# A state-space block with a mixture of experts: the short convolution done by TensorE instead of VectorE, a ReLU done by ScalarE, and a new order table

## The chip, the cores and the metric

One core of a Trainium2 chip runs the whole program in one launch. The metric is device time in microseconds (us), the median over runs of the same kernel. All data is float32.

## What is computed

The input is 4 images of 128 channels and 1024 tokens. Per image: a layer norm over channels; the 128 channels are cut into 4 groups of 32, and each group goes through the same "mamba" block; its result is normed, passes a small MLP, a skip, an output projection and a SiLU, and is added to the image. A mixture of 8 experts (top 2, hidden size 512) follows, computed densely. Cut to what the change touches:

```python
def mamba(x, W_in, W_conv, b_conv, W_xproj, W_dt, b_dt, A_log, D_par, W_outp):
    xz = x @ W_in.T
    xc, z = (xz[..., :DI], xz[..., DI:])
    xt = jnp.transpose(xc, (0, 2, 1))
    xt = lax.conv_general_dilated(xt, W_conv, (1,), [(KC - 1, 0)], feature_group_count=DI)
    xc = jax.nn.silu(jnp.transpose(xt + b_conv[None, :, None], (0, 2, 1)))
    x_dbl = xc @ W_xproj.T
    dt = jax.nn.softplus(x_dbl[..., :RK] @ W_dt.T + b_dt)
    ...
    ...  # scan: h = a * h + b over the tokens, y = sum over 16 states of h * c
    ...
    return y @ W_outp.T
```

The convolution is depthwise (each of the 64 inner channels by itself) and causal, with 4 taps (KC = 4).

## The kernel before, in words

**Units.** The work is cut into 8 units: 4 images, each in two halves of 512 tokens (T = 512). Four groups of 64 inner channels make two pairs of 128 partitions (pair 0, pair 1). For each unit the same list of named steps is run, with these stages:

- front: `mean`, `xc`, `sq`, `var`, `lnv`, `rs`, `xr`, `xn` norm the unit (`xn` is the normed tile). Then for each pair `wx` (TensorE, x part of the input projection, into the PSUM bank G0), `xev` (ScalarE copies G0 into the tile XC, which has 3 more columns in front, the halo), `conv` (VectorE, four taps into `cv`, and a halo copy or clear), `th` (ScalarE tanh), `xs` (VectorE, the SiLU's product), `xp`, `bc` (the B and C rows of 16 states, which SyncE writes to DRAM as `rows`), `dt`, `ab`, `ex`, `ln`, `w`, `mx`, `c`, `dtt` (the softplus: `mx` is max(v, 0) on VectorE from G0), `wz`, `tz`, `zs` (the gate). All of these share the one PSUM bank G0, one after another.
- scan: 32 tiles, one for each pair and state. `a`i on ScalarE, `b`i and `h`i (the scan instruction) on VectorE, `k`i keeps the last column for the second half, `g`i multiplies by C (24 of 32 on GpSimd, 8 on VectorE), `y`i adds up on GpSimd. SyncE loads `B`i and `C`i from `rows`, each broadcast to 128 partitions, into rings of 8 tiles.
- after it: `yz`, `wo`, `yc`, ... `Wo`, `x1`, `tn`, `lg`, `top`, `gate` (norms, MLP, router), then the experts: `up`i (TensorE, into one of two PSUM banks PU), `gl`i (ScalarE GELU into `hm`), `dn` (TensorE), `cb` (VectorE), `turn`, `out`, `store`.

**Order.** The table `TABLE` gives each step of each engine a number. The number modulo PERIOD = 32 is its place in a round, the number divided by 32 the window: in round r an engine runs the steps of window w for unit r - w. There are 5 windows, so 12 rounds for 8 units, and in the full rounds the front of one unit, the scan of the one before, and the experts of older ones lie beside each other. Each engine runs its steps strictly in that order and waits on semaphores for what it needs; SyncE's DMA queue does too, so a DMA that waits holds all DMAs behind it. A step is "name'window": the number of a step has no unit of time, only the order counts.

**ScalarE's tables.** `load_set` issues a table load wherever the set that a step needs (exp and ln, or gelu and tanh) differs from the one in place. Copy, Identity, Abs and Relu need none.

The steps that the change and the prediction touch are `front_step` of each engine, `step` of SyncE, the setup of VectorE, and the table. The waits of the convolution, for instance:

```python
for k in reversed(range(KC)):
    src = XC[:, q, pair, k:k + T]
    if k == KC - 1:
        ins = nc.vector.tensor_scalar(cv[:, :], src, cwh[:, k:k + 1], cwh[:, KC:KC + 1], ALU.mult, ALU.add)
    else:
        dve.wait_ge(*made(un, f"conv{pair}_{KC - 2 - k}"))
        ins = nc.vector.scalar_tensor_tensor(cv[:, :], src, cwh[:, k:k + 1], cv[:, :], ALU.mult, ALU.add)
```

Of the kernel before, what the change touches and what calls it, by code (L numbers as in the profile page):

```python
# [42 lines left out]
for _name, _width in (("onesC", P), ("ones32", P), ("ident", P), ("winx", P), ("winz", P), ("wxp", 4 * NS), ("wdlT", P),  # L43
                      ("wdt", P), ("woutT", PAIRS * P), ("cen32", P), ("fc1", P), ("fc2", G * P), ("Wo", P), ("Wg", E), ("b2", P),
                      ("tri", E * E)):
    MAT[_name] = (sum(w for _, w in MAT.values()), _width)
# [30 lines left out]
        dn3q2:104.761 up18:105.993 up19:106.037 dn3q3:106.118 up20:107.049 up21:107.342 dn4q0:107.488 dn4q1:108.445
        dn4q2:108.878 up22:110.638 up23:110.98 dn4q3:111.609 up24:111.634 up25:111.816 dn5q0:112.296 up26:112.471
        dn5q1:113.134 up27:113.583 dn5q2:113.733 dn5q3:113.861 up28:114.3 up29:114.568 dn6q0:114.573 dn6q1:114.785
        dn6q2:115.671 dn6q3:116.272 up30:117.345 up31:117.629 dn7q0:118.121 dn7q1:119.196 dn7q2:120.433  # L80
        dn7q3:120.607 turn:121.512
    """,
    ACTE: """
        lnv:13.94 rs:14.197 xn:14.941 xev0:16.292 th0:17.715 bc0:20.589 ab0:23.083 ex0:23.629 ln0:23.655 tz0:27.931
        a0:29.096 a1:29.216 a2:29.371 a3:30.127 a4:30.371 a5:30.425 a6:30.471 skip:30.772 xev1:30.889 a7:31.035
        th1:33.18 a8:33.71 a9:34.842 bc1:35.327 ab1:37.423 ex1:38.542 ln1:39.187 a10:39.28 a11:39.348 a12:39.649
        a13:39.84 tz1:41.33 a14:42.935 a15:43.044 a16:43.541 a17:43.822 a18:43.84 a19:43.926 a20:44.27 a21:44.494
        a22:46.121 a23:48.341 a24:49.228 a25:50.849 a26:51.871 a27:52.437 a28:53.022 a29:55.758 a30:56.565
        a31:56.964 yc:64.451 vl:67.115 vr:67.78 yn:71.023 gf0:72.222 gf1:73.303 gf2:74.126 gf3:74.822 tb:78.383
# [7 lines left out]
        xc:14.157 conv0:17.782 xs0:19.734 w0:23.139 mx0:23.923 dtt0:24.727 zs0:25.322 u0:28.493 b0:28.726 h0:29.923
        b1:30.071 k0:30.086 g0:30.617 h1:30.752 b2:31.653 k1:31.71 h2:31.867 k2:32.256 b3:33.094 conv1:34.453
        h3:34.71 b4:34.812 k3:35.133 xs1:35.207 h4:35.394 b5:35.558 g4:35.924 h5:36.303 k4:36.507 k5:37.449
        b6:37.487 h6:37.668 b7:37.695 k6:37.978 h7:38.095 b8:38.353 k7:38.456 w1:38.608 b9:39.189 h8:39.351  # L100
# [5 lines left out]
        k21:53.256 b23:53.407 h22:53.823 h23:54.144 b24:54.288 b25:54.335 h24:55.18 k22:55.347 k23:56.046 h25:56.123
        g24:56.137 k24:56.97 b26:57.12 b27:57.191 h26:57.199 k25:57.25 b28:57.376 k26:57.61 h27:58.19 h28:58.288
        b29:58.613 k27:58.735 g28:58.75 k28:59.642 h29:59.656 b30:59.905 b31:60.319 k29:60.332 h30:60.621 h31:60.719
        k30:61.144 k31:61.306 yz1:64.124 xi:78.777 vh:81.097 sl:81.534 tc:82.425 top:86.999 gate:88.034 acc:91.791
        cb0:91.913 cb1:98.372 cb2:102.987 cb3:106.879 cb4:112.477 cb5:114.391 cb6:118.229 cb7:119.71 out:121.104  # L110
# [99 lines left out]
def build(nc, x, vecs, mats, w1, w2, out):  # L210
    with ExitStack() as ctx:
# [875 lines left out]
```

## Time and profile before

| | |
|---|---|
| time, median of 3 runs | 971.16 us (969.92 to 974.16) |
| the profiled execution | 973.81 us, of which the span from first to last instruction is 971.9 us |
| VectorE (DVE) | 808.6 us busy, 83% of the span |
| TensorE (PE) | 758.1 us, 78% |
| ScalarE (ACT) | 684.1 us, 70% |
| GpSimd (POOL) | 673.2 us, 69% |
| DMA | 148.79 MB, mean 153 GB/s |
| granted TensorE clock, mean | 0.931 |

The shares are averages over three different stretches: some 40 us of filling, about 800 us in which VectorE is nearly always busy, and a tail of about 120 us in which it is nearly idle. What matters is read by stretch.

### The profile page before, as it was taken

To read this page: it belongs to the slowest core of one execution; us is meant where nothing else is said; L and a number is where in the kernel's file an instruction comes from. 1 tells how busy PE (TensorE), PEld (TensorE's weight loads), DVE (VectorE), ACT (ScalarE), POOL (GpSimd) and SP (SyncE) were. 2 spreads that over 40 slices of the span, in tenths; PEclk is the share of its full clock that TensorE was granted. 3 is DMA by queue.
4 is the path that set the end of the run, shared out by engine and by line. 5 is a ranking of instruction groups with operands and counts; after the bars stand their busy time and mean duration, and the time that the engine had idled before them with its cause. 6 is when DMAs were issued, how large, how long until landed. Compare 5 with 4: busy or idle time off the path is not lost. (4 is left out here: it accounts for less than half of the span.)

```text
span 971.9 us, 11590 instructions
## 1 busy us (share of the span) xinstructions
PE 758.1 (78%) x3142; PEld 439.4 (45%) x3142; DVE 808.6 (83%) x1338; ACT 684.1 (70%) x899; POOL 673.2 (69%) x524
## 2 busy tenths in 40 slices
PE   3322326477998889898989799879989798999997
PEld 1000001134456544554546445545455455756775
DVE  1599989999899999999899999999999999812312
ACT  2644725767898788777787889878887889453532
POOL 1189789787895989687877897688868898710000
PEclk9999996767999999998899899987999999999999
DMA  5556466536553566175733765265526574200000
GB/s 234 195 196 208 129 229 211 173 104 232 186 180 92 186 203 229 61 204 153 255 117 104 237 221 170 87 227 179 203 75 202 170 237 142 65 1 1 11 1 11
DMA packets 79104, 148.79 MB, mean 153 GB/s; under 512 B 9024, under 2 KB 9024, under 8 KB 78656
## 3 DMA queue, kind: packets, MB, share of 16 engines
q1 hardware_dynamic: 79040, 148.06, 47.3%
q8 instruction: 25, 0.41, 0.2%
q14 instruction: 39, 0.32, 0.1%
HBM read 143.83 MB, written 4.19 MB: 152 GB/s over the span
## 5 line engine op out<-in xcount | busy, mean ns | idle before, releaser
L517 PEld LDWEIGHTS PD<-W,hm 128*128 128x128 f32 x2048 | 264.9, 204 | 102.6 <-issue 79.8
L499 PE MATMUL PU<-tn,W 128*128 128x512 f32 x512 | 274.8, 645 | 41.7 <-ACT hm L669 41.7
L700 POOL TENSOR_TENSOR h<-h,CR 128x512 f32<-128x512 f32 x192 | 267.9, 1403 | 40.6 <-DVE carry L890 18.1
L517 PE MATMUL PD<-W,hm 128*128 128x128 f32 x2048 | 273.7, 289 | 18.2 <-DVE acc L991 10.0
L669 ACT ACTIVATE hm<-PU,vec 128x512 f32<-128x512 f32 x256 | 171.0, 686 | 133.4 <-PE PU L499 132.8
L709 POOL TENSOR_TENSOR yacc<-yacc,h 128x512 f32<-128x512 f32 x192 | 247.5, 1289 | 13.1
L616 ACT ACTIVATE a<-dt,vec,negA 128x512 f32<-128x512 f32 x256 | 190.1, 802 | 7.7 <-DVE h L883 6.8
L541 ACT ACT_TABLE_LOAD x135 | 173.2, 1283 | 2.4
L865 DVE TENSOR_TENSOR S<-U,BR 128x512 f32<-128x512 f32 x256 | 170.6, 681 | 0.3
L499 PEld LDWEIGHTS PU<-tn,W 128*128 128x128 f32 x512 | 91.1, 201 | 137.9 <-ACT hm L669 74.1
L991 DVE SCALAR_TENSOR_TENSOR acc<-PD,wts,acc 128x128 f32<-128x128 f32 x256 | 71.4, 341 | 78.0 <-PE PD L517 78.0
L883 DVE TENSOR_TENSOR_SCAN h<-a,carry,S 128x512 f32<-128x512 f32 x96 | 121.3, 1271 | 7.6 <-POOL yacc L709 3.9
L883 DVE TENSOR_TENSOR_SCAN h<-a,S 128x512 f32<-128x512 f32 x96 | 115.3, 1209 | 4.0 <-ACT a L616 3.0
L709 POOL TENSOR_TENSOR yacc<-yacc,g 128x512 f32<-128x512 f32 x48 | 62.3, 1298 | 1.1
L446 PE MATMUL G<-yc,mat 32*128 32x512 f32 x64 | 41.1, 725 | 17.4 <-ACT yc L641 13.9
L724 POOL TENSOR_TENSOR th<-cv,th 128x512 f32<-128x512 f32 x16 | 20.3, 1266 | 36.6 <-DVE th L837 36.6
L883 DVE TENSOR_TENSOR_SCAN S<-a,carry,S 128x512 f32<-128x512 f32 x32 | 40.9, 1277 | 0.0
L417 PE MATMUL G<-xs,mat 128*64 128x512 f32 x32 | 21.1, 747 | 25.3 <-DVE xs L819 25.3
L809 DVE SCALAR_TENSOR_TENSOR cv<-XC,cwh,cv 128x512 f32<-128x512 f32 x48 | 38.7, 807 | 1.7
L883 DVE TENSOR_TENSOR_SCAN S<-a,S 128x512 f32<-128x512 f32 x32 | 38.9, 1216 | 0.4
L412 PE MATMUL G<-xn,mat 64*128 64x512 f32 x32 | 22.3, 784 | 19.0 <-DVE mx L833 18.8
L407 PE MATMUL G<-xn,mat 64*128 64x512 f32 x32 | 22.3, 784 | 18.7 <-ACT xn L567 12.2
(114 smaller groups left out, 788.2 us busy)
## 6 DMA issues: line engine op xcount, KB each, us to landing
BR<-rows SPq DMA_DIRECT2D x256, 256.0 KB, 4.8
CR<-rows SPq DMA_DIRECT2D x256, 256.0 KB, 4.7
W<-in_w SPq DMA_DIRECT2D x2, 2048.0 KB, 12.5
X<-in_x SPq DMA_DIRECT2D x8, 256.0 KB, 5.5
rows<-bc SPq DMA_DIRECT2D x16, 128.0 KB, 2.7
x<-in_x SPq DMA_DIRECT2D x8, 256.0 KB, 4.0
out<-acc SPq DMA_DIRECT2D x8, 256.0 KB, 3.8
mat<-in_mats SPq DMA_DIRECT2D x1, 1156.0 KB, 5.2
```

Of the source, the lines that this page charges most:

```text
L446: nc.tensor.matmul(G1[:, :], m("fc1")[part, :], yc[part, :], start=True, stop=True, tile_position=(k * DM, 0)).then_inc(on(name), 1)
L499: nc.tensor.matmul(PU[i % 2][:, :], W1[:, e, c * P:(c + 1) * P], tn[:, q, :], start=True, stop=True)\
L517: last = nc.tensor.matmul(PD[:, s * P:(s + 1) * P], hm[:, (FC * e + c) % NM, s * P:(s + 1) * P], W2[:, FC * e + c, :], start=c == 0, stop= ...
L541: act.preload_act_table_set(name)
L616: nc.scalar.activation(a[:, i % NA, :], dt[:, un.half, pair, :], ACT.Exp, bias=v("zero"), scale=negA[:, state:state + 1]).then_inc(on(f"a{ ...
L669: nc.scalar.activation(hm[:, i % NM, :], PU[i % 2][:, :], ACT.Gelu, bias=v("eb1", i))\
L700: nc.gpsimd.tensor_tensor(h[:, at, :], h[:, at, :], CR[:, k % RING, i % BLOCK, :], ALU.mult)\
L709: nc.gpsimd.tensor_tensor(yacc[:, pair, :], yacc[:, pair, :], product, ALU.add).then_inc(on(f"y{i}"), 1)
L809: ins = nc.vector.scalar_tensor_tensor(cv[:, :], src, cwh[:, k:k + 1], cv[:, :], ALU.mult, ALU.add)
L865: nc.vector.tensor_tensor(S[i % 2][:, :], U[:, :], BR[:, k % RING, i % BLOCK, :], ALU.mult)\
L883: nc.vector.tensor_tensor_scan(states(i), a[:, i % NA, :], S[i % 2][:, :], start, ALU.mult, ALU.add)\
L991: last = nc.vector.scalar_tensor_tensor(acc[:, q, cols], PD[:, cols], wts[:, q, s, e:e + 1], acc[:, q, cols], ALU.mult, ALU.add)
```

## The change

- **Convolution into TensorE.** The weights of the projection, times 0.5 and times the tap, are laid out at setup as two 128 x 128 matrices `wconv`: the lower 64 rows hold one tap, the upper 64 the next. A new tile `taps` holds a pair's 64 normed channels (with halo) in its lower 64 partitions and the same shifted by one token in the upper 64. `wx` becomes two matmuls over 128 partitions, the second on `taps` two columns earlier, so that the four taps are summed in PSUM.
- **T0, T1.** `taps` is filled by two DMAs from `xn` for each pair, issued by SyncE, which wait for `xn`; `wx` waits for them. `xn` has a halo of 3 columns, kept by one small copy `halo` on VectorE for every image.
- **ScalarE.** `xev` (a copy) becomes `cv` (Identity with the bias, from G0), and `th` (tanh) reads G0 directly. `mx` (max with 0) moves from VectorE to ScalarE as Relu from G0.
- **Removed from VectorE:** `conv` (4 instructions a pair), its halo copy or clear, `mx`.
- **Order.** A new table, again 5 windows.

The diff, cut to its core:

```diff
 TABLE = {
     SP: """
-        X:0.663 rows0:15.133 B0:15.144 B1:18.097 B2:20.436 C0:21.549 C1:22.763 B3:22.996 B4:23.582 B5:23.776
+        X:0.855 T0:11.731 rows0:13.809 T1:14.55 B0:16.774 B1:17.392 B2:18.197 B3:20.111 B4:20.996 C0:22.545
...
+                elif name in ("T0", "T1"):
+                    pair = int(name[1])
+                    sp.wait_ge(*made(un, "xn"))
+                    if q:
+                        sp.wait_ge(halo_kept, un.image + 1)
+                    if un.follows(1):
+                        sp.wait_ge(*made(un, f"wx{pair}", 1))
+                    mine = slice(pair * P // PAIRS, (pair + 1) * P // PAIRS)
+                    sp.dma_start(taps[0:P // 2, pair, :], xn[mine, q, :]).then_inc(taps_in[pair], 16)
+                    sp.dma_start(taps[P // 2:P, pair, 1:HALO + T], xn[mine, q, 0:HALO + T - 1]).then_inc(taps_in[pair], 16)
...
                 elif name[:2] == "wx":
-                    if pair == 0:
-                        pe.wait_ge(*made(un, "xn"))
-                    else:
+                    pe.wait_ge(taps_in[pair], 32 * (n + 1))
+                    if pair:
                         pe.wait_ge(*made(un, "zs0"))
-                    nc.tensor.matmul(G0[:, :], m("winx")[half, :], xn[half, q, :], start=True, stop=True)\
+                    nc.tensor.matmul(G0[:, :], wconv[:, 0, :], taps[:, pair, HALO:HALO + T], start=True, stop=False)
+                    nc.tensor.matmul(G0[:, :], wconv[:, 1, :], taps[:, pair, 1:1 + T], start=False, stop=True)\
                         .then_inc(on(name), 1)
...
-                elif name[:3] == "xev":
+                elif name[:2] == "cv":
                     act.wait_ge(*made(un, f"wx{pair}"))
...
-                    nc.scalar.copy(XC[:, q, pair, HALO:HALO + T], G0[:, :]).then_inc(on(name), 1)
+                    nc.scalar.activation(cv[:, :], G0[:, :], ACT.Identity, bias=cbh[:, 0:1]).then_inc(on(name), 1)
...
-                    nc.scalar.activation(th[:, :], cv[:, :], ACT.Tanh, bias=v("zero")).then_inc(on(name), 1)
+                    nc.scalar.activation(th[:, :], G0[:, :], ACT.Tanh, bias=cbh[:, 0:1]).then_inc(on(name), 1)
...
+                elif name[:2] == "mx":
+                    act.wait_ge(*made(un, f"dt{pair}"))
...
+                    nc.scalar.activation(mx[:, :], G0[:, :], ACT.Relu, bias=v("bdt")).then_inc(on(name), 1)
...
+            link(nc.vector.scalar_tensor_tensor(wconv[:, :, :], m("winx").unsqueeze(1).to_broadcast([P, 2, P]), 0.5,
+                                                m("cw").rearrange("p (k c) -> p k c", k=2), ALU.mult, ALU.mult))
...
-                elif name[:4] == "conv":
...
+                elif name == "halo":
                     if q == 0:
-                        ins = nc.vector.tensor_copy(XC[:, 1, pair, 0:HALO], XC[:, 0, pair, T:T + HALO])
...
+                        nc.vector.tensor_copy(xn[:, 1, 0:HALO], xn[:, 0, T:T + HALO]).then_inc(halo_kept, 1)
...
-                elif name[:2] == "mx":
...
-                    nc.vector.tensor_scalar(mx[:, :], G0[:, :], v("bdt"), 0.0, ALU.add, ALU.max).then_inc(on(name), 1)
```

The new order at the places of which the prediction speaks. First TensorE, in a full round, from the matmul of the variance (`var`, reads fsq) to the first projection (`wx0`, reads xn before and taps now). PU is written by `up`, PD by `dn`; the other matmuls in between are `Wo` (reads hf) and `tm` (reads x). Before:

```order
L401 MATMUL G<-fsq,mat 128x512
L517 MATMUL PD<-W,hm 128x128 x4
L499 MATMUL PU<-tn,W 128x512
L456 MATMUL G<-hf,mat 128x512
L499 MATMUL PU<-tn,W 128x512
L517 MATMUL PD<-W,hm 128x128 x4
L499 MATMUL PU<-tn,W 128x512
L407 MATMUL G<-xn,mat 128x512
```

Now:

```order
L415 MATMUL G<-fsq,mat 128x512
L531 MATMUL PD<-W,hm 128x128 x4
L513 MATMUL PU<-tn,W 128x512
L470 MATMUL G<-hf,mat 128x512
L513 MATMUL PU<-tn,W 128x512
L531 MATMUL PD<-W,hm 128x128 x4
L513 MATMUL PU<-tn,W 128x512
L531 MATMUL PD<-W,hm 128x128 x8
L513 MATMUL PU<-tn,W 128x512
L475 MATMUL G<-x,mat 128x512
L531 MATMUL PD<-W,hm 128x128 x4
L420 MATMUL G<-taps,wconv 128x512
```

Between the variance and the projection TensorE now has twelve more `dn` matmuls, one more `up` and `tm`; a second matmul of `wx0` and two `up` follow.

Then SyncE's queue, in a full round, around the writing of pair 0's `rows` (`rows0`; BR and CR rows are loads of the rings, x is the residual's load). Before, from the loads of C21 to C23 on:

```order
L359 DMA CR<-rows 128x1x512 x3
L359 DMA BR<-rows 128x1x512
L359 DMA CR<-rows 128x1x512
L359 DMA BR<-rows 128x1x512 x2
L359 DMA CR<-rows 128x1x512
L346 DMA rows<-bc 64x512
L359 DMA BR<-rows 128x1x512
```

Now, from the residual's load on:

```order
L378 DMA x1<-in_x 128x512
L373 DMA BR<-rows 128x1x512
L353 DMA taps<-xn 64x515
L354 DMA taps<-xn 64x514
L373 DMA CR<-rows 128x1x512
L373 DMA BR<-rows 128x1x512
L373 DMA CR<-rows 128x1x512 x3
L360 DMA rows<-bc 64x512
L373 DMA CR<-rows 128x1x512
L373 DMA BR<-rows 128x1x512 x2
L353 DMA taps<-xn 64x515
L354 DMA taps<-xn 64x514
```

The two DMAs of T0 stand between B25 and C23; behind them, until `rows0`, are C23, B26 and C24 to C26, and behind `rows0` C27, B27 and B28 and then T1.

Last the same queue around pair 1's `rows` (`rows1`). Before, where the first row is B10, and the loads behind X are B11 to B14:

```order
L359 DMA BR<-rows 128x1x512
L346 DMA rows<-bc 64x512
L367 DMA out<-acc 128x512
L337 DMA X<-in_x 128x512
L359 DMA BR<-rows 128x1x512 x4
```

Now, where the first row of BR is B10 to B13:

```order
L373 DMA CR<-rows 128x1x512 x4
L360 DMA rows<-bc 64x512
L373 DMA CR<-rows 128x1x512
L341 DMA X<-in_x 128x512
L373 DMA BR<-rows 128x1x512 x4
L381 DMA out<-acc 128x512
```

B10 has moved from ahead of `rows1` to behind it, with C12 and X between, and the output's store has moved back.

## Rows read from the trace of the kernel before

**Rows 1.** The page's 40 slices of the span: busy tenths of TensorE and VectorE.
```profile
PE   3322326477998889898989799879989798999997
DVE  1599989999899999999899999999999999812312
```

**Rows 2.** Busy time by stretch, cut where a unit's first scan starts; then the tail.
```profile
core 0: us, PE busy (x) PEld busy (x) DVE busy (x) ACT busy (x) POOL busy (x), PEclk, DMA share, GB/s
42.20:129.40 87.20, 20.97 (x21) 4.57 (x20) 84.86 (x129) 50.98 (x67) 70.99 (x55) 1.00 0.63 207
129.40:229.50 100.10, 61.83 (x145) 24.50 (x146) 93.69 (x123) 58.50 (x79) 86.63 (x68) 0.76 0.57 180
335.50:752.50 417.00, 367.33 (x1570) 218.50 (x1569) 400.92 (x665) 344.27 (x453) 336.98 (x261) 0.93 0.54 172
855.00:972.00 117.00, 111.65 (x605) 76.56 (x603) 24.09 (x77) 50.52 (x70) 5.88 (x5) 0.99 0.01 5
```

**Rows 3.** Waits between 330 and 750 us (total, times, longest), of VectorE, then ScalarE.
```profile
DVE h L883 <- ACT a L616: 3.8, 3, 1.5
...
ACT hm L669 <- PE PU L499: 47.9, 50, 3.9
```

**Rows 4.** Groups of instructions of the whole run: count, busy us, mean ns, idle before.
```profile
L809 DVE SCALAR_TENSOR_TENSOR cv<-XC,cwh,cv 128x512 f32<-128x512 f32 x48 | 38.7, 807 | 1.7
...
L805 DVE TENSOR_SCALAR cv<-XC,cwh 128x512 f32<-128x512 f32 x16 | 12.1, 757 | 10.7 <-ACT XC L574 10.7
L833 DVE TENSOR_SCALAR mx<-G,vec 128x512 f32<-128x512 f32 x16 | 11.7, 731 | 0.0
```

**Rows 5.** Other groups between 335 and 750 us (four units), same columns.
```profile
L517 PE MATMUL PD<-W,hm 128*128 128x128 f32 x1021 | 140.0, 293 | 10.8 <-DVE acc L991 7.0 <-ACT hm L669 3.8
L499 PE MATMUL PU<-tn,W 128*128 128x512 f32 x255 | 138.8, 650 | 27.0 <-ACT hm L669 27.0
...
L883 DVE TENSOR_TENSOR_SCAN h<-a,carry,S 128x512 f32<-128x512 f32 x48 | 60.6, 1270 | 2.5 <-POOL yacc L709 1.0 <-ACT a L616 0.8 <-DVE h L883 0.3
...
L407 PE MATMUL G<-xn,mat 64*128 64x512 f32 x16 | 9.0, 641 | 0.0
...
L599 ACT ACTIVATE ab<-G,vec 128x512 f32<-128x512 f32 x8 | 5.5, 685 | 0.0
...
L574 ACT COPY XC<-G 128x512 f32<-128x512 f32 x8 | 4.6, 575 | 1.5 <-PE G L407 1.5
```

**Rows 6.** Instructions of the first unit in order of time: start, us, engine.
```profile
19.70 0.81 ACT L567 ACTIVATE xn<-X,vec 128x512 f32<-128x512 f32 x1 [1.37 <-POOL X L720]
...
20.57 2.07 PE L407 MATMUL G<-xn,mat 64*128 64x512 f32 x2 [3.78 <-ACT xn L567]
...
26.99 0.69 DVE L819 SCALAR_TENSOR_TENSOR xs<-th,cv 128x512 f32<-128x512 f32 x1 [0.71 <-ACT th L586]
...
30.41 0.53 SPq L346 DMA_DIRECT2D rows<-bc  x1
...
32.70 1.87 SPq L359 DMA_DIRECT2D BR<-rows  x3
33.25 1.28 ACT L541 ACT_TABLE_LOAD   x1
34.55 0.72 ACT L603 ACTIVATE cv<-ab,vec 128x512 f32<-128x512 f32 x1
```

**Rows 7.** DMA issues: count, KB each, median us from issue to landing.
```profile
BR<-rows SPq DMA_DIRECT2D x256, 256.0 KB, 4.8
...
rows<-bc SPq DMA_DIRECT2D x16, 128.0 KB, 2.7
...
mat<-in_mats SPq DMA_DIRECT2D x1, 1156.0 KB, 5.2
```

**Rows 8.** The chain that ended last, in the tail: start, us, what.
```profile
925.25 3.62 PE PU L499 x8
956.90 3.57 PE PD L517 x32
```

More of the change, by code:

```diff
@@ L67 @@
-        C21:42.823 C22:43.37 C23:43.978 B26:44.056 C24:45.419 B27:45.964 B28:46.09 C25:46.257 C26:47.463 C27:49.765
-        B29:50.466 C28:51.969 C29:52.369 C30:52.79 B30:52.876 B31:52.939 C31:54.218 res:58.623 store:128.373
+        X:0.855 T0:11.731 rows0:13.809 T1:14.55 B0:16.774 B1:17.392 B2:18.197 B3:20.111 B4:20.996 C0:22.545
+        C1:23.635 B5:23.73 C2:24.223 B6:24.34 C3:24.488 C4:24.598 C5:25.005 C6:25.076 B7:25.557 C7:26.131 B8:26.605
+        B9:27.531 C8:29.206 C9:30.413 C10:30.661 C11:31.015 rows1:32.23 C12:32.842 B10:32.884 B11:32.887 B12:33.419
@@ L69 @@
+        B13:33.433 B14:34.242 B15:34.384 B16:34.471 B17:36.372 C13:36.604 C14:37.507 C15:37.872 B18:37.954
+        C16:38.034 B19:38.906 C17:38.931 B20:39.132 B21:39.192 B22:39.585 B23:40.265 C18:41.158 B24:41.656
+        C19:41.826 C20:42.536 C21:42.735 C22:42.84 B25:43.496 C23:43.788 B26:44.321 C24:44.643 C25:45.449 C26:45.497
+        C27:46.067 B27:46.392 B28:46.499 C28:46.884 C29:48.051 C30:48.89 B29:49.049 B30:51.673 B31:53.794 C31:55.532
+        res:75.175 store:130.043
     """,
     PE: """
-        mean:13.728 var:15.137 wx0:16.601 xp0:20.136 dt0:21.932 wz0:25.778 wx1:29.662 xp1:35.603 dt1:36.278
@@ L77 @@
[L77 to L81, printed above, removed]
+        mean:16.555 var:19.367 wx0:23.315 xp0:25.541 dt0:26.359 wz0:28.822 wx1:34.608 xp1:39.392 dt1:40.607
@@ L95 @@
+        gl28:117.964 gl29:118.129 gl30:120.916 gl31:121.15
     """,
     DVE: """
[L97 to L100, printed above, removed]
@@ L106 @@
[L106 to L110, printed above, removed]
+        xc:17.476 halo:20.963 xs0:24.174 w0:27.228 dtt0:29.264 zs0:29.611 u0:31.146 b0:32.08 h0:32.291 k0:32.541
@@ L138 @@
 for _p in range(PAIRS):
-    INNER[f"conv{_p}"] = [f"conv{_p}_{k}" for k in range(KC)] + [f"halo{_p}"]
     INNER[f"c{_p}"] = [f"c{_p}", f"m{_p}"]
@@ L143 @@
 INNER["gate"] = ["es", "sum", "rcp", "gate"]
+INNER["halo"] = []
 INNER |= {f"k{_i}": [] for _i in range(TILES)}
@@ L286, in build @@
         rows_out, carried = sem("rows_out"), sem("carried")
+        taps_in = [sem(f"taps{p}_in") for p in range(PAIRS)]
+        halo_kept = sem("halo_kept")
         B_in = [sem(f"B{k}_in") for k in range(RING)]
@@ L411, in front_step @@
                     pe.wait_ge(*made(un, f"mx{pair}"))
-                    nc.tensor.matmul(G0[:, :], m("winz")[half, :], xn[half, q, :], start=True, stop=True)\
+                    nc.tensor.matmul(G0[:, :], m("winz")[half, :], xn[half, q, HALO:HALO + T], start=True, stop=True)\
                         .then_inc(on(name), 1)
                 elif name[:2] == "xp":
-                    pe.wait_ge(*made(un, f"xev{pair}"))
+                    pe.wait_ge(*made(un, f"cv{pair}"))
                     pe.wait_ge(*made(un, f"xs{pair}"))
@@ L579, in front_step @@
                 elif name[:2] == "th":
-                    act.wait_ge(*made(un, f"conv{pair}_{KC - 1}"))
+                    act.wait_ge(*made(un, f"wx{pair}"))
                     if pair:
@@ L622, in skip @@
                     act.wait_ge(*made(un, "xi", HALVES))
-                nc.scalar.activation(xskip[:, un.half, :], xn[:, un.half, :], ACT.Identity, bias=v("bfc2"),
+                nc.scalar.activation(xskip[:, un.half, :], xn[:, un.half, HALO:HALO + T], ACT.Identity, bias=v("bfc2"),
                                      scale=v("skip")).then_inc(on("skip"), 1)
@@ L1047, in lay_out @@
     w_in, w_xp = c["W_in"], c["W_xproj"]
+    taps = np.repeat(c["W_conv"].reshape(DI, KC), 2, axis=0)
+    for j in range(KC):
+        mat("cw")[j % 2 * P // 2:(j % 2 + 1) * P // 2, j // 2 * P:(j // 2 + 1) * P] = taps[:, KC - 1 - j]
     for k in range(G):
```

142 lines of the change are left out of this document (69 added, 73 removed).

## The prediction

> **What bounds the kernel now.** I read first the slices of the whole span, then the busy time by stretch, then the waits of the full rounds, then the groups of instructions, and last the chain that ended last. The slices [rows 1] show VectorE at 9 tenths from the third slice to the 34th, but for a few 8s, and TensorE busy alone in the last five. So there are three parts: a fill of 42 us up to the first scan, a body in which VectorE works without a break, and a tail.
>
> In the four full rounds from 335.5 to 752.5 us [rows 2] a round takes 417.0 / 4 = 104.25 us. VectorE is busy 400.92 / 4 = 100.2 us of it, idle 4.0; ScalarE is busy 86.1, GpSimd 84.2, TensorE 91.8. VectorE is the bound: its idle is small and comes in short waits, as those of scans for the decay [rows 3], while ScalarE waits 47.9 / 4 = 12.0 us a round for the `up` matmuls, which costs nothing while VectorE is the bound. TensorE's 91.8 holds time in which its matmuls wait: in the tail eight `up` records follow each other in 3.62 us and 32 `dn` records in 3.57 [rows 8], 0.45 and 0.11 us each, while in the full rounds [rows 5] 255 took 138.8 us and 1021 took 140.0. At the tail's pace those 278.8 us would be 229.3, so 12.4 us a round of TensorE's busy time are slack. The two filling rounds [rows 2] are VectorE's too: 84.9 of 87.2 us and 93.7 of 100.1, with ScalarE at 51 and 59. In the tail TensorE is busy 111.7 of 117 us.
>
> **The change, part by part.**
>
> *Convolution and max leave VectorE.* In the whole run the 48 multiply-adds took 38.7 us, the 16 first taps 12.1 and the 16 `mx` 11.7 [rows 4]: 62.5 us, 7.8 us a unit. The halo copies of a few columns are replaced by one of the same kind; I cost both at nothing. All of it lies on VectorE's path, so without new waits a full round is 104.25 - 7.8 = 96.4 us. What is late next: ScalarE, as follows.
>
> *ScalarE gets more.* `mx` reads G0 as `ab` does, at 0.685 us [rows 5]: two a round, +1.4. `cv` takes the place of the copy: Identity with a bias at the price of `ab`, 0.685 for 0.575 [rows 5], +0.2. Counted in the program's order, the new table has 20 table loads in a full round for 18 before (149 for 135 in all). A load takes 1.28 us, and the next activation starts 1.30 us after the load's start [rows 6]: two more are +2.6. ScalarE comes to 86.1 + 1.4 + 0.2 + 2.6 = 90.3 us, 94% of 96.4; its idle time of 18.2 us a round shrinks to 6.1. The Trainium skill (ScalarE: Activation LUTs, What ACT_TABLE_LOAD costs) puts a drain of about 1.38 us beside the load's 1.28, some 2.66 us for each switch of set; by it the two switches would cost 5.3 us and ScalarE 93.0. The trace agrees with the load's length and shows no such drain.
>
> The move of `mx` by itself trades 0.73 us of the full engine [rows 4] for 0.69 us [rows 5] of one with idle time, so the row speaks for it. The Trainium skill (ScalarE: Activation LUTs, Rules for kernel authors) says that relu and max belong on VectorE, not on ScalarE; by that rule the 11.7 us of `mx` would be no gain, and the forecast below would be 938 us. For this float32 tile read from PSUM the rows don't bear it out.
>
> *TensorE gets one more matmul per pair.* The 16 records of `wx` took 9.0 us [rows 5], 1.13 us per matmul of two records; two more a round are 2.3 us, 94.1 us in all. With the 12.4 us of slack above it would do with 82, so it does not bound a round of 96.4.
>
> *T0 and T1.* Each is two DMAs of 128 KB. The nearest row is the writing of `rows`, also 128 KB: issued at 30.41, the load that waits for it was issued at 32.70 [rows 6], 2.3 us; with the second issue of about 0.5 that is 2.8 us from `xn` to `wx`. The bounds are 2.3 (nothing ahead in the queue) and 5.3 (the 4.8 of a ring load among others [rows 7], and one issue). Who waits: TensorE at `wx0`, and the `up` behind it. In the new order TensorE has 12 more `dn` (24 records, 2.7 us), an `up` and `tm` (0.9 each) ahead of `wx0`, 4.5 us of work that covers the 2.8. T1 is issued long before `wx1`. I cost both at nothing in the full rounds. On SyncE's queue C23, B26, C24 to C26 and `rows0` stand behind T0's wait for `xn`, and C27, B27 and B28 behind `rows0`; their users stand at the end of the round, after `xs0`, so the cover is VectorE's own work there.
>
> *B10 goes behind `rows1`.* It now waits for `bc1`, then for the issues of `rows1`, C12 and X (0.5 each), and lands 4.8 us later [rows 7], 6.4 us after `bc1`. Between `xs1` and `b10` VectorE has five scans of 1.27 us [rows 5], 6.4 us, and about as much again in shorter steps. `bc1` follows `xs1` by a matmul and a copy; if ScalarE, now nearly full, is some 3 us late there, VectorE waits. This is one of the places for the allowance that follows.
>
> *New waits.* With four engines at 82 to 94 us of work in a round of 96.4 that wait for each other in fixed orders, VectorE's idle of 4.0 us should grow. No row shows by how much: the ends are 0 (the new order is as well matched as the old) and 4 (it doubles). I take 2 us a round, for the five full rounds: +10. The filling rounds get none, as ScalarE and TensorE have room there.
>
> *The fill.* From the end of `xn` to the first `xs` the path loses the copy (0.59) and the convolution (counted above), and gains T0 (2.8), the second matmul (2.07 [rows 6], TensorE runs at this pace there) and `cv` (0.69); `mx` adds 0.69 before the first scan, and the 0.7 of the first `mx` on VectorE was hidden and is no gain. The constants' load of 5.2 us [rows 7] grows by 256 columns, 11%: +0.6. Together +7.0.
>
> *The tail.* Behind `wo` of the last unit TensorE has the same matmuls as before but for one `up`: no change.
>
> **The sum.** -62.5 + 10 + 7.0 = -45.5 us. The profiled execution took 973.8 us (span 971.9 and 1.9 around it), so 928.3; it lies 2.65 us above the median of the runs, 971.16, so the forecast in terms of the median is **926 us**, with full rounds of 98.4 us. Each us in a full round counts five times.
>
> **Rivals.**
>
> *More than the busy time.* The new order also removes waits: VectorE's idle falls from 4.0 to about 1 us, a round is 93.4 us, the time 926 - 5 x 5.0 = 901. For it: TensorE's order gives more cover ahead of `wx0`. Against it: ScalarE then has 3 us of idle time a round.
>
> *ScalarE becomes the bound.* It keeps its waits for `up` of 12.0 us a round [rows 3], which is what two PSUM banks and in-order engines cost it: 90.3 + 12.0 = 102.3 us, 926 + 5 x 3.9 = 945. For it: ScalarE's room is all but gone. Against it: so far it could afford those waits, and a new order can put other work there. By the 2.66 us of the Trainium skill's page named above a round of this rival would be 105.0 and the time 959.
>
> *TensorE's queue, the slower one.* TensorE stands at `wx0` and at `wx1` until the DMAs land, the `up` behind them come late, and so ScalarE, `dn` and VectorE's `cb`. If nothing of its time is slack: 91.8 + 2.3 + the 12.4 in which it is not busy now + 2 x 2.8 = 112.1 us a round, 926 + 5 x 13.7 = 994. It decides from 107.4 us a round on, where the gain of the filling rounds is used up. Against it: the pace of the tail [rows 8], and the 4.5 us of cover.
>
> *Gain eaten up.* The waits of the last two meet by halves, near 107 us a round, and the time is what it was.
>
> **How the numbers follow.** The forecast (rounds of 96 to 100.5 us, 914 to 936) gets 0.55; more than the busy time 0.13; ScalarE as the bound 0.20; gain eaten up 0.04; TensorE's queue 0.08. What a measurement can tell from no change is about 0.5%, 4.9 us. The first three are faster by more: 0.88; the fourth is the same: 0.04; the last is slower: 0.08. The range of 902 to 948 takes in the forecast with both ends of the new waits, half of the first rival and most of the second, also with T at its upper bound, and leaves out about 0.2.
>
> **What would show it.** Right: starts of a unit's first scan 96 to 100 us apart in the full rounds; VectorE busy near 92.4 us of each and still fullest; ScalarE near 90 with 149 table loads; TensorE's waits for the taps short; the stretch behind the last scan as long as now. Wrong: ScalarE's waits for `up` still 12 us a round with VectorE waiting for decays or `th`; TensorE waiting for the taps by several us each round; VectorE waiting for ring loads such as B10 or B26; a longer tail.

## The result and the profile after

The changed kernel takes 919.07 us (median of 4 runs, 914.23 to 921.65), the kernel before 971.37 beside it: ratio 0.9452, 95% interval 0.9408 to 0.9497. Timed again it took 921.26 us (median of 4 runs), ratio 0.9475 (0.9454 to 0.9495). The first profile is of the fastest run, 914.23 us (span 912.4), the second of one of 920.34 (span 918.6); where a us matters, both are given.

The slices of the first profile, TensorE and VectorE, answer to [rows 1]:

```profile
PE   2521435678999899879997999889998997999997
DVE  1298999999999999999999989999999999702211
```

Busy time by stretch, columns as in [rows 2], the first two from the first scan of unit 0 to that of unit 2, the third from that of unit 3 to that of unit 7 (four full rounds), the last the tail:

```profile
43.40:124.00 80.60, 26.00 (x27) 6.25 (x25) 75.02 (x117) 53.31 (x69) 70.84 (x56) 0.52 0.71 234
124.00:215.90 91.90, 57.26 (x115) 22.45 (x116) 86.46 (x107) 64.67 (x84) 83.99 (x66) 0.65 0.61 196
...
311.90:699.20 387.30, 356.38 (x1589) 212.22 (x1588) 371.39 (x619) 359.35 (x468) 335.00 (x261) 0.98 0.60 191
...
800.00:912.40 112.40, 107.22 (x584) 73.48 (x582) 23.96 (x76) 48.10 (x67) 4.85 (x4) 1.00 0.01 5
```

And the full rounds of the second profile:

```profile
314.70:704.20 389.50, 358.66 (x1587) 213.35 (x1587) 373.79 (x619) 359.40 (x469) 334.33 (x261) 0.97 0.59 189
```

A full round takes 387.3 / 4 = 96.8 us, 97.4 in the second profile, against 104.25 before. VectorE is busy 92.8 (93.4) and idle 4.0 (3.9): it lost work and its idle time did not change. ScalarE is at 89.8, TensorE at 89.1.

Waits of the four full rounds (total, times, longest), VectorE, ScalarE, TensorE; they answer to [rows 3]:

```profile
DVE acc L993 <- PE PD L531: 7.7, 12, 1.5
DVE S L867 <- DMA BR<-rows: 1.4, 2, 1.2
...
ACT hm L693 <- PE PU L513: 13.6, 26, 1.9
...
PE G L420 <- DMA taps<-xn: 1.2, 3, 0.4
```

ScalarE's waits for `up` fell from 12.0 to 3.4 us a round (3.9 in the second profile). VectorE's waits for a scan's decay, 3.8 us in four rounds before [rows 3], are gone in the first profile and 0.3 us in the second; its waits for `dn` (the first line above) rose from 1.8 to 7.7. Groups of the same stretch, columns as in [rows 5]:

```profile
L531 PE MATMUL PD<-W,hm 128*128 128x128 f32 x1025 | 132.5, 281 | 4.2 <-DVE acc L993 2.3 <-ACT hm L693 1.9
L513 PE MATMUL PU<-tn,W 128*128 128x512 f32 x256 | 131.0, 615 | 18.7 <-ACT hm L693 18.6
...
L555 ACT ACT_TABLE_LOAD x80 | 102.6, 1283 | 1.5
...
L592 ACT ACTIVATE cv<-G,cbh 128x512 f32<-128x512 f32 x8 | 5.5, 686 | 0.0
...
L623 ACT ACTIVATE mx<-G,vec 128x512 f32<-128x512 f32 x8 | 5.3, 668 | 0.0
```

The new ScalarE work costs what was forecast: 0.686 us for `cv`, 0.668 for `mx`, 20 table loads a round. The start of the first unit in order of time answers to [rows 6]:

```profile
20.11 0.81 ACT L582 ACTIVATE xn<-X,vec 128x512 f32<-128x512 f32 x1 [1.38 <-POOL X L744]
...
20.94 0.56 SPq L353 DMA_DIRECT2D taps<-xn  x1
...
23.94 2.07 PE L420 MATMUL G<-taps,wconv 128*128 128x512 f32 x2 [6.75 <-DMA taps<-xn]
...
29.13 0.69 DVE L828 SCALAR_TENSOR_TENSOR xs<-th,cv 128x512 f32<-128x512 f32 x1 [8.01 <-ACT cv L592]
...
34.43 1.28 ACT L555 ACT_TABLE_LOAD   x1
35.73 0.72 ACT L627 ACTIVATE cv<-ab,vec 128x512 f32<-128x512 f32 x1
```

From the end of `xn` to the end of `xs` it is 8.9 us, 7.2 before. The first scan starts at 43.4 us (44.6 in the second profile), 42.2 before. By stretches of the second profile the span lost 53.3 us: +2.4 up to the first scan, -7.0 and -7.1 in the filling rounds, -36.7 from unit 2's first scan to unit 7's, -5.0 behind it.

### The profile page after: what moved, and what is told of

The parts are those of the page before. It is cut to its first block and busy times, and to the rows that moved or that the text cites. A ratio compares the mean times of both kernels' runs of the same rounds, so it can differ in the third digit from the quotient of the medians.

```text
span 912.4 us, 11641 instructions
## 1 busy us (share of the span) xinstructions
PE 745.0 (82%) x3174; PEld 430.2 (47%) x3174; DVE 748.3 (82%) x1248; ACT 712.3 (78%) x929; POOL 667.6 (73%) x524
## 5 line engine op out<-in xcount | busy, mean ns | idle before, releaser
L531 PEld LDWEIGHTS PD<-W,hm 128*128 128x128 f32 x2048 | 253.3, 194 | 91.9 <-issue 76.5
L513 PE MATMUL PU<-tn,W 128*128 128x512 f32 x512 | 263.1, 620 | 29.3 <-ACT hm L693 29.1
L724 POOL TENSOR_TENSOR h<-h,CR 128x512 f32<-128x512 f32 x192 | 254.1, 1329 | 30.6 <-DVE carry L892 18.0
L531 PE MATMUL PD<-W,hm 128*128 128x128 f32 x2048 | 261.6, 280 | 9.0 <-DVE acc L993 5.3
L733 POOL TENSOR_TENSOR yacc<-yacc,h 128x512 f32<-128x512 f32 x192 | 254.1, 1323 | 8.1
L640 ACT ACTIVATE a<-dt,vec,negA 128x512 f32<-128x512 f32 x256 | 194.4, 804 | 5.3 <-DVE h L885 4.6
L513 PEld LDWEIGHTS PU<-tn,W 128*128 128x128 f32 x512 | 85.9, 194 | 113.6 <-ACT hm L693 69.1
L420 PE MATMUL G<-taps,wconv 128*128 128x512 f32 x32 | 24.2, 848 | 26.9 <-DMA taps<-xn 17.4
L763 POOL TENSOR_TENSOR x<-x,hf 128x512 f32<-128x512 f32 x8 | 12.1, 1508 | 40.2 <-DVE hf L932 33.4
L907 DVE TENSOR_TENSOR g<-S,CR 128x512 f32<-128x512 f32 x48 | 32.3, 672 | 0.3
```

The costliest lines, as they stand in the source:

```text
L513: nc.tensor.matmul(PU[i % 2][:, :], W1[:, e, c * P:(c + 1) * P], tn[:, q, :], start=True, stop=True)\
L531: last = nc.tensor.matmul(PD[:, s * P:(s + 1) * P], hm[:, (FC * e + c) % NM, s * P:(s + 1) * P], W2[:, FC * e + c, :], start=c == 0, stop= ...
L640: nc.scalar.activation(a[:, i % NA, :], dt[:, un.half, pair, :], ACT.Exp, bias=v("zero"), scale=negA[:, state:state + 1]).then_inc(on(f"a{ ...
L724: nc.gpsimd.tensor_tensor(h[:, at, :], h[:, at, :], CR[:, k % RING, i % BLOCK, :], ALU.mult)\
L733: nc.gpsimd.tensor_tensor(yacc[:, pair, :], yacc[:, pair, :], product, ALU.add).then_inc(on(f"y{i}"), 1)
L907: nc.vector.tensor_tensor(product, S[i % 2][:, :], CR[:, k % RING, i % BLOCK, :], ALU.mult)\
```

## The experiments

The theory: VectorE's busy time bounds the kernel, so what leaves VectorE is the gain, as long as the order keeps its waits where they were. The rivals: ScalarE, or the chain from `xn` over the taps and TensorE to `xs`, sets the round. All runs together, per full round (starts of first scans of units 3 and 7, a quarter of the distance). Each ratio is to the kernel before as timed beside that run, 971.37 to 972.79 us:

| kernel | median us | ratio (95%) | round | VectorE busy, idle |
|---|---|---|---|---|
| before | 971.37 | 1 | 104.25 | 100.2, 4.0 |
| after | 919.07 | 0.9452 (0.9408 to 0.9497) | 96.8 | 92.8, 4.0 |
| after_again | 921.26 | 0.9475 (0.9454 to 0.9495) | 97.4 | 93.4, 3.9 |
| old_order | 1031.25 | 1.0607 (1.0590 to 1.0624) | 112.5 | 93.6, 19.0 |
| old_order_T0_early | 980.56 | 1.0080 (1.0052 to 1.0107) | 105.8 | 94.0, 11.8 |
| old_order_T0_early_cover | 963.31 | 0.9906 (0.9882 to 0.9929) | 102.4 | 94.5, 7.9 |
| new_order_T0_late | 967.88 | 0.9957 (0.9941 to 0.9973) | 104.2 | 92.1, 12.1 |
| second_copy_of_taps | 920.09 | 0.9467 (0.9447 to 0.9488) | 96.7 | 92.8, 3.9 |
| one_matmul | 909.68 | 0.9359 (0.9338 to 0.9380) | 96.4 | 92.7, 3.7 |
| mx_on_vector | 922.78 | 0.9475 (0.9444 to 0.9506) | 98.1 | 94.2, 3.8 |
| before_mx_on_scalar | 977.31 | 1.0029 (0.9998 to 1.0060) | 104.8 | 99.3, 5.5 |
| more_scalar | 928.21 | 0.9548 (0.9523 to 0.9573) | 98.1 | 93.1, 5.0 |
| vh_acc_on_scalar | 914.07 | 0.9408 (0.9378 to 0.9439) | 96.0 | 90.8, 5.2 |
| vh_acc_better_place | 911.81 | 0.9389 (0.9364 to 0.9414) | 95.6 | 91.1, 4.5 |

**The instructions of the change in the old order (old_order).**

```diff
 TABLE = {   # that of the kernel before, with
+    SP: T0:14.9 T1:15.2
-    ACTE: xev0:16.292 xev1:30.889
+    ACTE: cv0:17.716 cv1:33.181 mx0:23.64 mx1:39.188
-    DVE: conv0:17.782 conv1:34.453 mx0:23.923 mx1:39.798
+    DVE: halo:17.782
```

> The changed kernel's instructions in the order of the table of before: T0 and T1 stand ahead of and behind rows0, cv behind th, mx between ex and ln (pair 1: behind ln), halo where conv0 was; everything else keeps its old place. Theory 1 (VectorE's work alone sets a full round): VectorE has the same instructions as in the changed kernel, so rounds of about 97 us and 915 to 928 us. Theory 2 (the new order is needed: with the old one ScalarE keeps its waits for the up matmuls of about 12 us a round and VectorE waits for ScalarE): rounds of 99 to 102 us, 935 to 950 us, with VectorE idle 6 to 9 us a round instead of 4.

Both theories missed: 1031.25 us, slower than the kernel before by 6%, although VectorE's busy time fell as in the changed kernel. Its waits, then TensorE's, in the four full rounds:

```profile
DVE acc L995 <- PE PD L533: 47.5, 4, 11.9
DVE xs L830 <- ACT cv L594: 19.1, 4, 5.3
...
PE G L422 <- DMA taps<-xn: 36.2, 4, 9.2
```

TensorE stands 9.1 us a round for the taps, `up` and `dn` behind `wx0` come late, and VectorE waits 11.9 for `dn` and 4.8 for `cv`. In the unit followed in the trace `xn` ends at 527.69, T0 is issued at 532.88, behind loads of the rings that wait for free buffers, and `wx0` starts at 537.23.

**T0 five loads ahead in SyncE's queue, then more cover on TensorE (old_order_T0_early, old_order_T0_early_cover).** The second kernel has three `dn` steps and one `up` more ahead of `wx0`.

```diff
-    SP: T0:14.9
+    SP: T0:12.04
-    PE: wx0:16.601      # the second kernel, beside the edit above
+    PE: wx0:17.95
```

> The kernel of the old order (1031 us; rounds of 112.5 us, in which TensorE waited 9.1 us a round for the taps, of them 5.2 because T0 was issued that long after xn: SyncE's queue was held by ring loads ahead of it) with T0 six entries earlier in SyncE's queue, ahead of B26, C24, B27, B28 and C25. Theory Q (T0's place in the queue makes most of the loss): TensorE's wait for the taps falls to about 4 us a round, rounds of 106 to 108 us, 995 to 1010 us. Rival R (the loads then stand behind T0's wait for xn and come late themselves): VectorE or GpSimd wait for the rings, rounds stay above 110 us, 1020 us or more.

> The same with wx0 moved behind eight more dn groups' worth of TensorE's order (behind dn5q3, as in the new table, with one up and three dn steps more ahead of it). Theory Q with cover: what is left of TensorE's wait for the taps is hidden by that work, rounds of 102 to 105 us, 955 to 990 us. If the rest of the new order is what matters (ScalarE's waits for the up matmuls, GpSimd's waits), it stays above 105 us a round, 990 us or more. If that cover alone were all, it would reach rounds of 97 to 99 us, 920 to 935 us.

With T0 issued as `xn` ends the time fell by 50.7 us to 980.56, more than Theory Q forecast. TensorE's wait for the taps fell to a quarter:

```profile
PE G L422 <- DMA taps<-xn: 10.1, 4, 2.5
...
DVE acc L995 <- PE PD L533: 21.4, 4, 5.4
```

With more of TensorE's own work ahead of `wx0` both lines are gone, another 17.3 us, within the range of Theory Q with cover. What is left at 963.31 us:

```profile
DVE xs L830 <- ACT cv L594: 15.2, 4, 4.3
DVE th L841 <- ACT cv L629: 6.1, 8, 1.0
...
ACT hm L695 <- PE PU L515: 47.4, 52, 2.5
```

ScalarE keeps its 11.9 us a round of waits for `up`, as before the change [rows 3], and is late for `cv`; the other 42 to 44 us to the changed kernel are the rest of the new order, which was not split further.

**The new order, with T0 five loads later (new_order_T0_late).**

```diff
-    SP: T0:11.731
+    SP: T0:13.8
```

> The changed kernel in its own order, but T0 stands five ring loads later in SyncE's queue: behind C23, B26 and C24 to C26, just ahead of rows0. In the changed kernel these five are issued behind T0 within 5.7 us. Theory 1 (T0's place in the queue is by itself worth several us a round, as the runs in the old order read): T0 is issued up to 5 us behind the end of xn, TensorE stands at wx0 for 2 to 5 us, cv, th and xs0 come as much later, full rounds of 100 to 104, 935 to 955. Theory 2 (the old order lost its time because nothing there had room for a late wx0, and the new order has room for a few us): TensorE waits for the taps, but VectorE's idle time stays at 4 to 5 us a round, rounds of 97 to 98, 918 to 925.

The first theory, and past its range: 967.88 us, nearly the whole gain gone. The same steps of a unit in order of time, first of the changed kernel, then of this one:

```profile
463.92 0.81 ACT L582 ACTIVATE xn<-X,vec 128x512 f32<-128x512 f32 x1
...
464.75 0.50 SPq L353 DMA_DIRECT2D taps<-xn  x1
...
467.71 1.13 PE L420 MATMUL G<-taps,wconv 128*128 128x512 f32 x2 [0.41 <-DMA taps<-xn]
468.68 1.02 PE L421 MATMUL G<-taps,wconv 128*128 128x512 f32 x2
...
470.58 0.70 ACT L592 ACTIVATE cv<-G,cbh 128x512 f32<-128x512 f32 x1
...
473.82 1.37 DVE L828 SCALAR_TENSOR_TENSOR xs<-th,cv 128x512 f32<-128x512 f32 x1
```

```profile
492.75 7.53 SPq L375 DMA_DIRECT2D CR<-rows  x3
...
493.84 0.80 ACT L584 ACTIVATE xn<-X,vec 128x512 f32<-128x512 f32 x1
...
500.39 0.54 SPq L355 DMA_DIRECT2D taps<-xn  x1
...
504.57 2.07 PE L422 MATMUL G<-taps,wconv 128*128 128x512 f32 x2 [7.35 <-DMA taps<-xn]
...
506.44 1.91 PE L423 MATMUL G<-taps,wconv 128*128 128x512 f32 x2
...
508.98 0.68 ACT L594 ACTIVATE cv<-G,cbh 128x512 f32<-128x512 f32 x1
...
509.77 0.69 DVE L830 SCALAR_TENSOR_TENSOR xs<-th,cv 128x512 f32<-128x512 f32 x1 [5.95 <-ACT cv L594]
```

In the changed kernel `cv` is ready 7.4 us after the start of `xn` (471.28 - 463.92), and VectorE comes to `xs` 2.5 us later: that is all the room of pair 0 in this unit. In the first two units there is at most 0.2 us of it, in the other six 2.0 to 3.7. Here the loads ahead hold T0 until 500.39 (between 490 and 505 us SyncE waits 5.9 us for GpSimd and 2.8 for VectorE to free tiles of the rings), and `cv` is ready after 15.8 us; 8.5 us later less the room of 2.5 is, but for rounding, the 5.95 us that VectorE waits. In the four full rounds it waits 5.4 us a round there (21.7), and 4.0 for `dn` (16.2) where the changed kernel waits 1.9 (7.7): together 7.5 of the 8.1 us by which its idle time grew. The busy time by stretch adds that TensorE, idle in the wait, comes back at the lower clock:

```profile
334.70:751.30 416.60, 363.76 (x1586) 216.50 (x1585) 368.35 (x619) 360.45 (x469) 333.77 (x261) 0.94 0.56 177
...
497.00:504.00 7.00, 0.22 (x2) 0.03 (x1) 6.82 (x14) 3.01 (x4) 6.84 (x7) 0.89 0.35 114
504.00:509.00 5.00, 4.43 (x5) 1.83 (x6) 0.00 (x0) 0.61 (x2) 0.52 (x1) 0.50 0.02 3
```

**The price of T itself (second_copy_of_taps).**

```diff
+                    for to in (spare, taps):
-                    sp.dma_start(taps[0:P // 2, pair, :], xn[mine, q, :]).then_inc(taps_in[pair], 16)
+                        sp.dma_start(to[0:P // 2, pair, :], xn[mine, q, :]).then_inc(taps_in[pair], 16)
...
-                    pe.wait_ge(taps_in[pair], 32 * (n + 1))
+                    pe.wait_ge(taps_in[pair], 64 * (n + 1))
```

> The changed kernel with each of T0 and T1 issued twice: first into a tile that nothing reads, then into taps, and wx waits for both. Two more DMA issues of some 0.5 us stand ahead of wx0 and of wx1, with 256 KB more for a pair. Theory 1 (the taps are covered in the full rounds by TensorE's work ahead of wx0, which starts 3.0 us after T0's issue; only the fill pays): the fill grows by 1 to 2 us, full rounds stay within 0.6 of 97, 919 to 924. Theory 2 (T0's 3.0 us are on the path of every unit, so the changed kernel pays them now): 1.1 to 2 us more for each of the 7 units behind the first too, full rounds 98.2 to 99, 929 to 935, with a wait of TensorE for the taps of 1 us or more a round.

The first theory: 920.09 us, rounds of 96.7. TensorE's wait for the taps rose from 0.3 to 1.7 us a round (6.9 in four rounds), and in the full rounds `cv` came 1.0 us later behind the start of `xn`. That is less than the room, of which 1.0 to 2.7 us were left from the third unit on, and VectorE's idle time stayed at 3.9 us a round.

**One matmul for two (one_matmul).**

```diff
-                    nc.tensor.matmul(G0[:, :], wconv[:, 0, :], taps[:, pair, HALO:HALO + T], start=True, stop=False)
-                    nc.tensor.matmul(G0[:, :], wconv[:, 1, :], taps[:, pair, 1:1 + T], start=False, stop=True)\
+                    nc.tensor.matmul(G0[:, :], wconv[:, 0, :], taps[:, pair, HALO:HALO + T], start=True, stop=True)\
```

> The changed kernel with one matmul in wx instead of two; it leaves out two of the four taps of the convolution. Theory 1 (TensorE has slack in the full rounds, the second matmul of 1.1 us is hidden there, only the fill pays for it): the fill is 1.0 us shorter, full rounds stay within 0.6 of 97, 915 to 921. Theory 2 (the chain T, wx, cv, th, xs is on the path in each round): 2.3 us less a round and as much in the filling rounds, 903 to 908, rounds of 94 to 95.

In between: 909.68 us, some 1.0% less than the changed kernel. The full rounds:

```profile
311.20:696.60 385.40, 352.99 (x1570) 212.55 (x1570) 370.75 (x618) 359.85 (x469) 334.58 (x261) 0.96 0.60 191
```

A round is 0.5 to 1.0 us shorter, of the 2.3 that the matmuls take, and the first scan comes at 42.7 us, 0.7 to 1.9 earlier. VectorE's idle time fell by only 0.2 to 0.3 us a round; the rest is its busy time, which differs by 0.6 between the two executions of the changed kernel as well. By the medians, 9.4 to 11.6 us of which the fill has 0.7 to 1.9, the second matmul isn't wholly free in the rounds either; the profiled rounds alone would not show it clear of that 0.6. Which chain it lengthens there stays open.

**mx alone, in the new order and in the old (mx_on_vector, before_mx_on_scalar).** The first is the changed kernel with `mx` back on VectorE, the second the kernel before with `mx` alone on ScalarE.

```diff
-                    nc.scalar.activation(mx[:, :], G0[:, :], ACT.Relu, bias=v("bdt")).then_inc(on(name), 1)
+                    nc.vector.tensor_scalar(mx[:, :], G0[:, :], v("bdt"), 0.0, ALU.add, ALU.max).then_inc(on(name), 1)
...
-    ACTE: mx0:28.05 mx1:42.944
+    DVE: mx0:27.229 mx1:41.911
```

```diff
-                    nc.vector.tensor_scalar(mx[:, :], G0[:, :], v("bdt"), 0.0, ALU.add, ALU.max).then_inc(on(name), 1)
+                    nc.scalar.activation(mx[:, :], G0[:, :], ACT.Relu, bias=v("bdt")).then_inc(on(name), 1)
...
-    DVE: mx0:23.923 mx1:39.798
+    ACTE: mx0:23.64 mx1:39.188
```

> The changed kernel with mx alone back on VectorE, behind w, in the form of before. VectorE gets 1.46 us a unit, ScalarE loses 1.34. Theory 1 (VectorE bound): full rounds of 98.3 us, 11 to 12 us longer than the changed kernel, about 930. Theory 3 (ScalarE, 93% busy, is by now the bound or as good as that): no longer or shorter, 908 to 920.

> The kernel before, its order and its convolution, with mx alone moved to ScalarE, at the place in ScalarE's order that the number which it had on VectorE gives. Theory 1 (VectorE's busy time is the bound of the kernel before, and ScalarE's 18 us of idle time a round take the two activations): VectorE loses 1.46 us a round and 11.7 in all, 958 to 964, rounds of 102.6 to 103.3. Theory 2 (the order is tight: a step more on an engine that works in a fixed order shifts what stands behind it, and takes the gain): 968 to 978, rounds of 104 or more. The rule that max belongs on VectorE expects no gain either.

In the new order `mx` on VectorE costs 1.5 to 3.7 us by the medians (922.78 against 921.26 and 919.07), with intervals that overlap. The ends of the intervals that lie farthest apart, 0.9408 and 0.9506, are 9.5 us, so the 11.7 are not there, but neither theory is settled: the four runs spread from 917.65 to 928.23, and the profile below is of the slowest, whose round of 98.1 us is what the first theory forecast. In the old order the move gains nothing: 1.0029 (0.9998 to 1.0060). Full rounds of the first, then of the second:

```profile
317.20:709.50 392.30, 360.95 (x1587) 214.16 (x1586) 376.93 (x628) 354.72 (x461) 331.89 (x261) 0.96 0.60 188
```

```profile
334.50:753.60 419.10, 367.75 (x1571) 216.19 (x1570) 397.25 (x657) 348.01 (x461) 335.99 (x261) 0.93 0.54 171
```

In the old order VectorE is busy 0.9 us less a round and idle 1.5 more. In the four rounds its waits for `th` grew from 2.3 to 4.1 us, those of scans for ScalarE's decay from 3.8 to 5.3 and those of scans for GpSimd's sums from 1.0 to 2.9; the wait for the softplus' `cv`, beside which `mx` was put, stayed (3.1 and 3.2).

**More work on ScalarE (more_scalar).** Three further Relu of the same size ahead of each `mx`, into tiles that nothing reads: 6 a round, 3.5 us of ScalarE's busy time.

```diff
+                    for k in range(3):
...
+                        nc.scalar.activation(junk[:, k, :], G0[:, :], ACT.Relu, bias=v("bdt")).then_inc(more, 1)
                     nc.scalar.activation(mx[:, :], G0[:, :], ACT.Relu, bias=v("bdt")).then_inc(on(name), 1)
```

> The changed kernel with three more Relu of 128x512 from G0 ahead of each mx, into tiles that nobody reads: 3.6 us of ScalarE's time more a round, of the 6.9 us that it is idle. Theory 1 (VectorE bound, ScalarE with room): at most 1 us a round, 919 to 927 us. Theory 3 (ScalarE at its limit): the whole 3.6 us a round shows, 945 us or more. In between says that each us of ScalarE's is partly on the path.

The time rose by 7 to 9 us, to 928.21, just past the range of the first theory, and rounds by 0.7 to 1.3; VectorE's idle time grew to 5.0 us a round. ScalarE, now busy 373.18 / 4 = 93.3 of 98.1 us, took most of the added work out of its idle time, and passed on a part. It is not the bound of the changed kernel, but next to it.

**Two more steps off VectorE (vh_acc_on_scalar, vh_acc_better_place).** `vh` (scale and bias from PSUM) and the start of the accumulator `acc` go to ScalarE; the second kernel puts `acc` one `gl` earlier.

```diff
-    DVE: vh:84.187 acc:95.138
+    ACTE: vh:82.709 acc:96.7       # the second kernel: acc:96.5
```

> The changed kernel with two more steps moved from VectorE to ScalarE in the same manner: vh (scale and bias of G1, 0.80 us, behind tb) and acc (copy of G1, 0.66 us, behind gl7). VectorE 1.46 us a round less, ScalarE about 1.35 more. Theory 1: full rounds of 95.4 us, 10 to 12 us shorter than the changed kernel, about 908. Theory 3: as long as the changed kernel or longer, 917 to 930.

> vh and acc on ScalarE as before, with acc one step earlier in ScalarE's order, ahead of gl7: in the run before VectorE's first cb waited 2.3 us a round for acc, behind gl7 and its up. Theory 1 (VectorE's work and waits set the round): that wait falls to under 1 us, full rounds of 95 us, 6 to 12 us shorter than the changed kernel, about 909. If ScalarE is the bound: no change from 914 us.

914.07 and 911.81 us. The first kernel, 5 to 7 us below the changed one, lies between its two theories; the second, 7 to 9 us below, is as the theory of VectorE's work and waits forecast. It is the fastest full kernel here, 0.9389 of the kernel before (0.9364 to 0.9414), and faster than the changed one. VectorE's waits in the second's full rounds, then its busy time by stretch:

```profile
DVE acc L994 <- PE PD L533: 8.5, 12, 1.4
DVE xn L835 <- ACT xn L584: 1.7, 2, 1.1
...
DVE acc L994 <- ACT acc L692: 0.2, 1, 0.2
```

```profile
309.80:692.10 382.30, 352.96 (x1586) 212.15 (x1585) 364.41 (x610) 363.86 (x477) 333.69 (x261) 0.98 0.60 193
```

In the first kernel VectorE waits 7.7 us in four rounds for ScalarE's `acc`; one place earlier that is 0.2. With VectorE at 91.1 and ScalarE at 91.0 us of 95.6 the two are level.

## Why the prediction was right, and where it was not

The time, 919 us against 926 forecast, and the direction came as forecast; single terms did not.

- **The bound held.** VectorE's idle time stayed at 4.0 us a round, in all kernels in the new order with T0 in its place between 3.7 and 5.2, and the round followed VectorE's busy time.
- **What leaves VectorE**, -62.5: its busy time over the run fell from 808.6 to 748.3, -60.3 us. In a full round it was 6.8 to 7.4 for 7.8 forecast. The part of it named `mx`, 11.7 us, was too large: by the two runs above it is worth 1.5 to 3.7 us by the medians in the new order, 9.5 at the most, and nothing in the old. The rule that max belongs on VectorE (the Trainium skill, ScalarE: Activation LUTs, Rules for kernel authors) was by these medians closer for this step than my term, though its total of 938 us was not. The price of the instruction isn't why: 0.668 us on ScalarE, 0.731 on VectorE [rows 4]. In the old order the move lengthened VectorE's waits. The halo copy, put at nothing, took 0.17 us in the first unit and 1.23 to 1.24 in the three later ones that have one (last section).
- **New waits**, +10: the term that failed. In sum they were 0, the lower end: in the four full rounds VectorE's waits for `dn` rose from 1.8 to 7.7 us, those for the decay, `th` and the softplus' `cv` fell from 9.2 to 0.3. I argued from the sum of busy times, four engines at 82 to 94 us; ScalarE did come to 89.8 (90.3 forecast), but the new order cut its waits for `up` by 8.1 to 8.6 us a round, more than it was given. Nor did VectorE wait for B10: 1.4 us in four rounds for all loads.
- **wx's second matmul**, nothing in the rounds: up to 1 us a round by one_matmul, not nothing.
- **T0**, 2.8 us and covered: 3.0 us from the end of `xn` to `wx0`, TensorE waiting 0.3 a round, and a second copy costs nothing. But the cover that counts is not TensorE's alone. It is also the 2.0 to 3.7 us between `cv` being ready and VectorE coming to `xs`, which I had not worked out, and SyncE's queue decides whether they hold. The prediction asked what stands behind T0 in that queue; for what stands ahead it allowed the landing of a ring load, not the time that loads ahead wait for free buffers. Five loads moved ahead of T0 cost 47 to 49 us.
- **The fill**, +7.0. The -62.5 counts 3.2 us of convolution and 0.7 of `mx` that stood ahead of the first scan, so the first scan was forecast 3.1 us later; it came 1.2 and 2.4 later. The chain from `xn` to `xs` grew by 1.7 as worked out; the load of the constants by 0.4 (the first step that waits for it was released at 6.83 us, 6.43 before), and `xp` took 1.04 us for 1.94.
- **The tail**: from the start of the last scan to the end 124.7 us before, 125.0 after; no change, as forecast.
- **The sum** by the second profile: 973.81 to 920.34, -53.5 against -45.5. Without the +10 it would have been -55.5; the other 2 are less than two executions of the changed kernel differ by (914.23 and 920.34). That the rest fits so closely is in part luck: by the medians `mx` gave 8 to 10 us less than its term, and which part gave more is not shown.
- **The rivals.** Two of them are real states of these instructions. old_order is TensorE's queue, with rounds of 112.5 us where the rival said 112.1. With T0 early and covered ScalarE keeps its 11.9 us of waits for `up`, with rounds of 102.4 where the rival said 102.3. That the numbers meet is luck: in old_order TensorE waits 9.1 us a round at `wx0` and not at `wx1`, where the rival had 2 x 2.8, and with T0 early and covered ScalarE is busy 86.9 us, not 90.3, and has other waits. The states are those named, and the new table, not the moved work, keeps the kernel out of both.

The Trainium skill (ScalarE: Activation LUTs, What ACT_TABLE_LOAD costs) would add a drain to each of the two further loads a round. The changed kernel doesn't show it either: in its first unit an activation ends at 34.41, a load starts at 34.43 and the next activation at 35.73, 1.30 us later.

## What to carry to other kernels

Work taken off the busiest of several in-order engines is gained only under an order that keeps that engine's waits where they were: the same instructions took 919 or 1031 us here, so compare the order's waits, not only the sums of busy time. For each value that now comes over another engine or a DMA, read the room, from the time it is ready to the time its in-order user comes to it (2.0 to 3.7 us here), and what stands ahead of its DMA in the queue. A step of under 1 us moved alone can come back as waits of the same size, as `mx` did in the old order; run it by itself before counting it.

## What the runs showed of the hardware

A late transfer cost more than its lateness. In new_order_T0_late `wx0` started 6.9 us later behind `xn` than in the changed kernel (10.7 against 3.8 from the start of `xn`), but `cv` was 8.5 us late. TensorE had stood idle for 7.35 us, the granted clock was 0.50 between 504 and 509 us, which is 1.2 GHz, and the same two matmuls took 3.8 us from first start to last end instead of 2.0. By 510 to 512 us the granted clock was 1.00 again.

Some of VectorE's instructions last longer beside GpSimd. The halo copy, three columns wide, took 0.17 us in the first unit, where GpSimd was idle. In the three later units that have it, it began 0.5 us after a GpSimd instruction and ended within 0.03 us of that instruction's end:

```profile
367.07 1.72 POOL L724 TENSOR_TENSOR h<-h,CR 128x512 f32<-128x512 f32 x1
...
367.58 1.23 DVE L824 COPY xn<-xn 128x3 f32<-128x3 f32 x1
```

`xs`, which reads two tiles of SBUF (the on-chip memory other than PSUM), took 0.69 us with GpSimd idle and up to 1.63 beside it, while `mx`, read from PSUM, took 0.72 to 0.75 us in all 16 cases of the kernel before. So VectorE's busy time holds some waiting for GpSimd, which shifts with the order, and a step's mean length is not exactly what its removal gives back: the two `mx` of a round took 1.46 us, and without them VectorE was busy 0.9 us less in the old order.
